# A windowed attention: scores in two parts behind the products with v, half of the output projections among the head pairs, and v's bias on VectorE

## The edit

Five things are done together. (1) A pair of scores is made in two parts, one for each half `h` of the heads, each with its own mask matmuls on half of the columns; the parts come one in each step, behind `mix(n-1)`, where before a whole one came ahead of `turn(n)` in odd steps. (2) The y of blocks 0 and 1 is turned and projected among the steps of blocks 1 and 2 of the same sequence, through the bank `misc`; blocks 2 and 3 stay with the next products. (3) v's bias is added by VectorE into `biased` (the memory of `hn`), and TensorE's bias matmuls go. (4) ScalarE copies turned y ahead of the rounding of a chunk, not behind it. (5) The projections of the first two blocks are added by VectorE at steps 17 and 25, the last two together as before.

```diff
...
         NEXT_NORM, NEXT_TURN = 1, 4
 
-        VALUES_MADE, VALUES_LOW = (3, 5), (5, 7)
+        VALUES_MADE, VALUES_ADDED, VALUES_LOW = (3, 5), (4, 6), (6, 8)
         VECTOR_SUMS = (0, 1, 7, 9)
-        TURNS = {1: (0,), 2: (1,), 3: (2,), 4: (3,), 5: (4,), 6: (5,), 7: (6,), 8: (7,)}
-        PROJECTS = {3: 0, 5: 1, 7: 2, 9: 3}
+        EARLY = 2
+        TURNS = {2: (4,), 3: (5,), 5: (6,), 6: (7,)}
+        PROJECTS = {4: 2, 8: 3}
         CHAIN = 4 * BPS
 
         def keys(blk):
@@ -420,7 +421,6 @@
 
                 dve.memset(v_high[:, :, :, DH:VW], 1.0).then_inc(ones, 1)
                 dve.memset(v_low[:, :, :, DH:VW], 0.0).then_inc(ones, 1)
-                dve.memset(one_row[:, :], 1.0).then_inc(ones, 1)
 
                 def rows_norm(b):
 
@@ -431,12 +431,14 @@
                     dve.tensor_tensor(hn[:, :, :], hn[:, :, :],
                                       g.stat.rr[:, blks].unsqueeze(2).broadcast_to([P, BPS, D]), ALU.mult).then_inc(normed, 1)
 
-                def add_proj(b, first):
-                    if first:
+                def add_proj(b, blk):
+
+                    if blk == 0:
                         dve.wait_ge(u_made, 3)
-                    dve.wait_ge(projected, b * BPS + BPS)
-                    at = g.u[:, bass.DynSlice(b * BPS, BPS), :]
-                    dve.tensor_tensor(at, misc[:, :].rearrange("p (i d) -> p i d", d=D), at, ALU.add).then_inc(added, 1)
+                    n = 1 if blk < EARLY else BPS - EARLY
+                    dve.wait_ge(projected, b * BPS + blk + n)
+                    at = g.u[:, bass.DynSlice(b * BPS + blk, n), :]
+                    dve.tensor_tensor(at, misc[:, 0:n * D].rearrange("p (i d) -> p i d", d=D), at, ALU.add).then_inc(added, 1)
 
                 def rope(b, tail):
 
@@ -456,14 +458,22 @@
                                 dve.wait_ge(rope_summed, b * NCH + k)
                             at = rope_a[:, k % ROPES, :]
                             dve.tensor_tensor(at, at, rope_b[:, k % ROPES, :], ALU.add).then_inc(rope_summed, 1)
-                        if k in VALUES_LOW:
-                            h = VALUES_LOW.index(k)
+                        if k in VALUES_ADDED:
+                            h = VALUES_ADDED.index(k)
+                            dve.wait_ge(v_made, b * 2 + h + 1)
+                            if h:
+                                dve.wait_ge(v_parted, b * 2 + h)
+                            for j in range(2):
+                                last = dve.tensor_tensor(biased[:, j], v_banks[h][:, j * KVH * DH:(j + 1) * KVH * DH].rearrange("p (h e) -> p h e", e=DH),
+                                                         c.row_bv.rearrange("p (h e) -> p h e", e=DH), ALU.add)
+                            last.then_inc(v_added, 1)
+                        if k + 1 in VALUES_LOW:
+                            h = VALUES_LOW.index(k + 1)
                             dve.wait_ge(v_rounded, b * 2 + h + 1)
-                            at = (slice(None), slice(2 * h, 2 * h + 2), slice(None), slice(0, DH))
-                            dve.tensor_tensor(v_low[at], v_banks[h][:, :].rearrange("p (j h e) -> p j h e", j=2, e=DH), v_high[at],
+                            dve.tensor_tensor(v_low[:, 2 * h:2 * h + 2, :, 0:DH], biased, v_high[:, 2 * h:2 * h + 2, :, 0:DH],
                                               ALU.subtract).then_inc(v_parted, 1)
                     if tail is not None:
-                        add_proj(tail, True)
+                        add_proj(tail, EARLY)
 
                 def pairs(b, last):
                     n_link = [0]
@@ -477,7 +487,7 @@
 
                         blk, pr = divmod(n, PAIRS)
                         k, half = divmod(pr, 2)
-                        dve.wait_ge(scored, b * NM + n // 2 + 1)
+                        dve.wait_ge(scored, b * NP + 2 * (n // 2) + 2)
                         w = keys(blk)
                         at = neg[:, blk, 4 * k + half:4 * k + 4:2]
                         dve.tensor_reduce(at, scores[n % 4][:, 0:2 * w].rearrange("p (h k) -> p h k", h=2),
@@ -530,6 +540,8 @@
                             sink_terms(n // PAIRS)
                         if n > PAIRS and n % PAIRS == 1:
                             scales(n // PAIRS - 1)
+                        if n > 2 * PAIRS and n < NP and n % PAIRS == 1 and n // PAIRS - 2 < EARLY:
+                            add_proj(b, n // PAIRS - 2)
                         if n == NEXT_NORM and not last:
                             rows_norm(b + 1)
                     assert n_link[0] == CHAIN, n_link[0]
@@ -540,7 +552,7 @@
                     pairs(b, False)
                     rope(b + 1, b)
                 pairs(NB - 1, True)
-                add_proj(NB - 1, False)
+                add_proj(NB - 1, EARLY)
 
             @block.sync
             def _(sp):
@@ -592,27 +604,27 @@
                     act.wait_ge(y_turned, b * 2 * BPS + j + 1)
                     if j % 2 == 0 and j:
                         act.wait_ge(projected, b * BPS + j // 2)
-                    act.activation(yT[:, 4 * (j % 2):4 * (j % 2) + 4, :], av[:, :].rearrange("p (j q) -> p j q", q=P),
+                    src = misc if j < 2 * EARLY else av
+                    act.activation(yT[:, 4 * (j % 2):4 * (j % 2) + 4, :], src[:, :].rearrange("p (j q) -> p j q", q=P),
                                    ACT.Copy).then_inc(yT_ready, 1)
 
                 def round_values(b, h, tail):
-                    act.wait_ge(v_made, b * 2 + h + 1)
+                    act.wait_ge(v_added, b * 2 + h + 1)
                     if tail is not None:
                         act.wait_ge(mixed, b * NP)
-                    act.activation(v_high[:, 2 * h:2 * h + 2, :, 0:DH], v_banks[h][:, :].rearrange("p (j h e) -> p j h e", j=2, e=DH),
-                                   ACT.Copy).then_inc(v_rounded, 1)
+                    act.activation(v_high[:, 2 * h:2 * h + 2, :, 0:DH], biased, ACT.Copy).then_inc(v_rounded, 1)
 
                 def round_chunks(b, tail):
 
                     for k in range(NCH):
+                        if tail is not None:
+                            for j in TURNS.get(k, ()):
+                                copy_y(tail, j)
                         act.wait_ge(rope_summed, b * NCH + k + 1)
                         dst = k_high[:, k, :] if k < KCH else q_high[:, k - KCH, :]
                         act.activation(dst, rope_a[:, k % ROPES, :], ACT.Copy).then_inc(rope_rounded, 1)
-                        if k in VALUES_MADE:
-                            round_values(b, VALUES_MADE.index(k), tail)
-                        if tail is not None:
-                            for j in TURNS.get(k, ()):
-                                copy_y(tail, j)
+                        if k in VALUES_ADDED:
+                            round_values(b, VALUES_ADDED.index(k), tail)
 
                 def pairs(b, last):
                     def exps(n):
@@ -649,6 +661,9 @@
                             round_probs(n - 1)
                         if n and n % PAIRS == 0:
                             exp_sinks(n // PAIRS - 1)
+                        j = n % PAIRS - 5
+                        if n > PAIRS and n < NP and j in (0, 1) and n // PAIRS - 1 < EARLY:
+                            copy_y(b, 2 * (n // PAIRS - 1) + j)
                         if n == NEXT_TURN + 1 and not last:
                             scale_rows(b + 1)
 
@@ -659,7 +674,7 @@
                     pairs(b, False)
                     round_chunks(b + 1, b)
                 pairs(NB - 1, True)
-                for j in range(2 * BPS):
+                for j in range(2 * EARLY, 2 * BPS):
                     copy_y(NB - 1, j)
 
             @block.tensor
@@ -678,15 +693,19 @@
                         pe.wait_ge(y_ready, b * BPS + blk + 1)
                     if j:
                         pe.wait_ge(yT_ready, b * 2 * BPS + j)
+                    if j % 2 == 0 and 0 < j <= 2 * EARLY:
+                        pe.wait_ge(added, b * (EARLY + 1) + j // 2)
+                    dst = misc if j < 2 * EARLY else av
                     for q in range(4):
                         ch = 4 * (j % 2) + q
-                        last = pe.transpose(av[:, q * P:(q + 1) * P], y[:, blk, 2 * ch:2 * ch + 2, :].rearrange("p h e -> p (h e)"), ident)
+                        last = pe.transpose(dst[:, q * P:(q + 1) * P], y[:, blk, 2 * ch:2 * ch + 2, :].rearrange("p h e -> p (h e)"), ident)
                     last.then_inc(y_turned, 1)
 
                 def project(b, blk):
                     pe.wait_ge(yT_ready, b * 2 * BPS + 2 * blk + 2)
+                    at = max(blk - EARLY, 0)
                     for ch in range(QCH):
-                        last = pe.matmul(misc[:, blk * D:(blk + 1) * D], yT[:, ch, :], g.w_proj[:, ch, :], start=ch == 0, stop=ch == QCH - 1)
+                        last = pe.matmul(misc[:, at * D:(at + 1) * D], yT[:, ch, :], g.w_proj[:, ch, :], start=ch == 0, stop=ch == QCH - 1)
```

(57 more changed lines are left out.)

## The program it belongs to

```python
B, T, D = (4, 512, 128)        # in the kernel: NB = 4 sequences of SEQ = 512 rows
H, KV, DH = (16, 4, 64)
WINDOW = 128
h = _rmsnorm(x, attn_norm_w)
qkv = h @ qkv_w + qkv_b
...
q = _apply_rope(q, sin, cos)
k = _apply_rope(k, sin, cos)
...
logits = jnp.einsum('bhqd,bhkd->bhqk', q, k) / math.sqrt(DH)
mask = (j > i) | (i - j > WINDOW)
logits = jnp.where(mask, -jnp.inf, logits)
lse = jax.nn.logsumexp(logits, axis=-1, keepdims=True)
denom_log = jnp.logaddexp(lse, attn_sink.reshape(1, H, 1, 1))
attn = jnp.exp(logits - denom_log)
y = jnp.einsum('bhqk,bhkd->bhqd', attn, v)
x = x + (y.reshape(...) @ proj_w + proj_b)
```

## Where the time went without the edit

| what | value |
| --- | --- |
| median time of 3 runs | 1840.33 us (1839.35 to 1841.98) |
| profiled execution | 1839.82 us, span 1838.0 us |
| TensorE matmul busy | 1242.5 us (68%) |
| VectorE busy | 1158.0 us (63%) |
| ScalarE busy | 824.6 us (45%) |
| GpSimd busy | 695.7 us (38%) |
| probabilities' exponentials, ScalarE, line 627 | 200.0 us, 512 times, mean 446 ns |
| row maxima, VectorE, line 483 | 156.5 us, 256 times, mean 615 ns |
| low parts of the probabilities, VectorE, line 490 | 158.5 us, 256 times, mean 619 ns |
| first stretch of products between two sequences, TensorE | from 123.70 to 164.49 us |
| bias row of v in that stretch, TensorE, line 715 | 1.12 us for two matmuls, twice |
| turn of half a y block there, TensorE, line 683 | 0.60 us, eight times |

### One profiled run, no edit

How to read it: one execution, slowest core, us unless ns; L and a number is a source line. 1 busy time by engine, 2 the same in 40 slices (tenths; PEclk the granted TensorE clock), 3 DMA queues, 4 the chain that set the end, 5 groups by cost and what they waited for, 6 DMA issues and landing times. The chain is left out here.

```text
span 1838.0 us, 34798 instructions
## 1 busy us (share of the span) xinstructions
PE 1242.5 (68%) x10657; PEld 848.7 (46%) x10740; DVE 1158.0 (63%) x2988; ACT 824.6 (45%) x1985; POOL 695.7 (38%) x746
## 2 busy tenths in 40 slices
PE   3787878885278717877777766687888875378700
PEld 1455545555156504646464542455555554266400
DVE  4775848583945437878788745866758573755422
ACT  1554647373244304656565531545546462345300
POOL 1523141410077656363634003422231410177475
PEclk9899999997589957989898977899999996599955
DMA  4400000000034711000000000000000000034712
GB/s 120 151 1 2 1 1 2 1 2 24 0 83 100 75 42 24 13 23 11 23 11 12 1 0 1 1 1 2 1 2 1 1 1 24 11 96 99 71 50 64
DMA packets 59888, 52.91 MB, mean 29 GB/s; under 512 B 13426, under 2 KB 51956, under 8 KB 59764
## 3 DMA queue, kind: packets, MB, share of 16 engines
q0 software_dynamic: 10240, 20.99, 7.2%
q1 hardware_dynamic: 47588, 29.16, 5.4%
q10 hardware_dynamic: 1936, 1.07, 0.2%
HBM read 33.36 MB, written 15.73 MB: 27 GB/s over the span
## 5 line engine op out<-in xcount | busy, mean ns | idle before, releaser
L627 ACT ACTIVATE f_probs<-bank,f_neg_max 128x256 f32<-128x256 f32 (+1 forms) x512 | 200.0, 446 | 45.6 <-DVE f_neg_max L483 38.1
L572 POOL TENSOR_TENSOR f_y<-f_raw,f_scale 128x1024 f32<-128x1024 f32 x32 | 60.9, 1903 | 419.5 <-DVE f_scale L519 419.5
L1094 POOL DMA_INDIRECT f_tile_rows<-rows,f_tile_tokens x192 | 184.1, 959 | 51.6 <-issue 49.7
L490 DVE TENSOR_TENSOR f_p_low<-bank,f_p_high 128x512 f16<-128x512 f32 (+1 forms) x256 | 158.5, 619 | 67.9 <-ACT f_p_high L642 67.3
L642 ACT ACTIVATE f_p_high<-bank 128x512 f16<-128x512 f32 (+1 forms) x256 | 140.1, 547 | 98.3 <-PE bank L763 98.2
L780 PE MATMUL bank<-f_v_low,f_p_high 128*128 128x65 f16 x896 | 109.6, 195 | 80.7 <-DVE f_p_low L490 79.8
L483 DVE TENSOR_REDUCE f_neg_max<-bank 128x2 f32<-128x512 f32 (+1 forms) x256 | 156.5, 615 | 10.1 <-PE bank L747 10.0
L763 PE MATMUL bank<-const,f_probs 128*128 128x128 f32 x896 | 154.0, 289 | 8.5 <-ACT f_probs L627 8.5
L1178 DVE COPY f_tile_actT<-bank 128x128 f32<-128x128 f32 x192 | 56.0, 291 | 138.3 <-PE bank L1142 137.6
L448 DVE SCALAR_TENSOR_TENSOR f_rope_a<-bank,qk_bias,const 128x512 f32<-128x512 f32 x80 | 59.8, 748 | 121.6 <-PE bank L697 121.6
L780 PEld LDWEIGHTS bank<-f_v_low,f_p_high 128*128 128x128 f16 x896 | 82.7, 97 | 113.8 <-DVE f_p_low L490 106.5
(11 more groups left out here) (300 smaller groups left out, 3676.7 us busy)
## 6 DMA issues: line engine op xcount, KB each, us to landing
expert_rows<-f_tile_y SPq DMA_DIRECT2D x192, 64.0 KB
w_up<-in_L_ffn_W_up SPq DMA_DIRECT2D x2, 2048.0 KB, 12.0
f_tile_rows<-rows,f_tile_tokens POOLq DMA_INDIRECT x192, 2.7
rows<-f_rms_rows SPq DMA_DIRECT2D x8, 256.0 KB, 2.6
l_own_a<-l_dup SPq DMA_DIRECT2D x16, 128.0 KB, 2.4
l_fetched_rows<-expert_rows,l_slots POOLq DMA_INDIRECT x64, 2.5
f_c_rows<-expert_rows,route_slot POOLq DMA_INDIRECT x64, 2.5
out_dram<-x SPq DMA_DIRECT2D x1, 1024.0 KB, 5.1
```

The lines of the kernel that those rows point to most:

```text
L490: dve.tensor_tensor(p_low[:, n % 2, 0:m // P, :], turned[n % 2][:, 0:m].rearrange("p (j q) -> p j q", q=P), p_high[:, n % 2, 0:m // P, :], ...
L572: pool.tensor_tensor(y[:, blk, :, :], raw[:, blk % 2, :, 0:DH], scale[:, blk % 2, :].unsqueeze(2).broadcast_to([P, HEADS, DH]), ALU.mult). ...
L627: last = act.activation(probs[:, n % 2, h, 0:w], scores[n % 4][:, h * w:(h + 1) * w], ACT.Exp, bias=neg[:, blk, col:col + 1])
L1094: pool.indirect_dma_start(out=rows[:, j, :], out_offset=None, in_=g.rows_dram, in_offset=bass.IndirectOffsetOnAxis(ap=idx[:, j:j + 1], axi ...
```

## A guess before measuring

In later blocks no engine is full and a loop of waits sets the pace. Costs and gains, 73 + 14 + 16 - 81 - 19 - 3, came to 0, so 1841 us was predicted, range 1810 to 1872 us.

## Timing with the edit

The edit cost 2.1% of the run time.

The changed kernel takes 1877.4 us (median of 4 runs, 1876.51 to 1880.82) against 1839.84 us before: a ratio of 1.0206, with a 95% interval of 1.0189 to 1.0224. It is 37.6 us slower. The profiled execution has a span of 1879.0 us against 1838.0 us.

The account below looks back on a forecast made before the run.

Parts of the forecast that it names:

- a balance of costs among the head pairs and gains between the sequences: Whole kernel: losses of 73, 14 and 16 us against gains of 81, 19 and 3 us, summing to 0.
- The mechanism: Later blocks: a score's second part ends just before its row maximum, which stands ahead of low parts the next product needs.
- The term for the first blocks: First block of each sequence: the change adds some 14 us in all, given without a working.
- the cost of cutting a score in two: TensorE's scores: two halves take 1.29 us, the same as a whole score, so no added cost.
- The loop of the later blocks: Later blocks: two steps take about 4.4 us instead of 3.73, 0.65 more; 3 us a block, 73 us over 24 blocks.
- the early turns and projections: Turning and projecting y among the steps: costs some 16 us, half hidden in the new gaps.
- The gains: Outside the blocks' steps: 81 us between sequences, 19 us in the final tails, 3 us in the first products.
- Between the sequences: Six stretches between sequences: TensorE loses about 8 us of work and most copy waits, VectorE bounds near 27 us; 81 us gained.
- the tails: The two final tails, half as long: 19 us gained.
- the first products: The two first products: taking v's bias off TensorE gains 3 us.
- The other side: Later blocks: maximum ready sooner than the loop says, steps lose only 1.5 us a block, about 1805 us; faster by over 0.2%: 0.42.

## Review

### Why the prediction was wrong

The prediction said 1841 us, a balance of costs among the head pairs and gains between the sequences, and 1877.4 us was measured. The mechanism held in the later blocks. The term for the first blocks was much too small, and the cost of cutting a score in two was put at nothing.

**Main cause of the slowdown: the half scores in their new place.** The change makes the scores in two halves behind the product with v, so that the second half comes only just before VectorE's row maximum reads it. With the whole scores put back ahead of the turn of the probabilities and all the rest of the change kept, the kernel took 1789.87 us. The scores thus cost 87.5 us, and the rest of the change gives 50 us. Of the 87.5, 62 are the place (with both halves put back ahead of the turn 1815.48 us) and 25.6 the cut. And of the place nearly all is lateness: with both halves behind the product but complete one step earlier the kernel took 1821.08 us. (Against both halves ahead of the turn, the later blocks took 5.0 us less there and the first blocks 13.6 more.)

**The loop of the later blocks: the waits right, one term 0.2 us short.** The prediction held that the second half of a score would end just before its maximum, that this maximum stands ahead of the low parts in VectorE's order, and that two steps would take 4.4 us instead of 3.73 (its terms add up to 4.44, 0.71 more and not the 0.65 that it went on with). The trace has 4.59. For the later blocks it forecast 73 us with the scores alone, and the kernel before with only the scores changed took 74.3 us more there; with the early turns and projections it forecast 89, and the trace has 92.7, of which these turns and projections are 18.4. That these sums came so close is partly luck: two steps lost 0.86 us and not 0.65, but the last two steps of each sequence, which have no score left to make, lost nothing (from one copy of av to the next 2.92 us before and 2.91 after). The Trainium skill ("PSUM — Partial Sum Buffer", section "Engine vs sequencer instructions") calls the queues of ScalarE, VectorE and GpSimd strictly first in, first out; the trace agrees, as low parts whose inputs were there at 132.37 us started only at 133.73, behind a maximum for which VectorE had stood idle for 1.77 us. Putting the maximum behind the low parts gave back 42 us and not all, since the exponentials that need it then held up the high parts in ScalarE's queue, which waited 1.53 us.

**What a half score costs: missed.** The prediction gave two halves the 1.29 us of a whole score, so it put the cut at nothing. A whole score took 1.29 us and two halves 1.50 us, with the same columns, so each of 128 scores costs 0.21 us more, 27 us, and 25.6 us were measured for the cut. This is also nearly what the loop was short by. Each half starts with mask matmuls on the full 128 rows and goes on with matmuls on 64 rows, so there are twice as many changes between the two shapes. The Trainium skill ("TensorEngine Tiling (Array Packing)", section "Key Properties") says that changing the tiling mode drains TensorE. The traces agree: from the last matmul on 64 rows to the next on 128 rows pass 0.20 us where the same matmuls follow each other every 0.11 us, and the way back costs about as much. The extra mask instructions cost nothing beside this, since two masks of 256 columns start 0.11 us apart and two of 512 columns 0.22.

**The first blocks: the step that failed.** A first block is the first 128 rows of a sequence, from its first row maximum to the scaling of its y. The prediction put "some 14 us" on the eight of them, without a working, and the trace has 45.8 us, from 139.5 to 185.3 us. These 32 us are most of the 36.4 us by which the prediction missed. The runs divide the 45.8. With whole scores ahead of the turn and the rest of the change kept, first blocks took 148.5 us, so 9.1 us come without the scores. With the halves in that place they took 155.8, so the cut costs 7.3. With both halves behind the product but complete one step earlier they took 169.4, so the stand behind the products costs 13.6. The lateness of the second half costs the remaining 15.8.

Two things in them were not seen. First, the products with the weights ended sooner, and so the load of ScalarE's exponential table, 1.28 us, came to stand behind the start of the first maximum in four of the eight first blocks, where before it was over by then; TensorE waited up to 3.15 us for the first probabilities. The Trainium skill ("ScalarE: Activation LUTs", section "What ACT_TABLE_LOAD costs") gives about 1283 ns for the load, as measured here. Second, the granted clock of TensorE was at its lower level, 1.2 GHz, for 110.0 us of the eight first blocks, against 37.3 before. In the run with whole scores ahead, the first block of the last sequence runs the same instructions in both stages; in the one it was at the full clock throughout, in the other it had 6.83 us at the lower level and took 1.70 us longer. At that price the further 72.7 us at the lower level cost some 18 us of the 45.8, an estimate; it cuts across the division above. The blocks that lost the most, 7.8 and 7.9 us, are those of the last sequences, which have no table load and no row norm within them: 14.23 us at the full clock before, 22.13 at 0.61 of it after, and 16.89 at the full clock with only the scores changed. What lets the clock fall in one of these kernels and not in another stays open.

**The gains: right but for the smallest.** Between the sequences the prediction had 81 us, and the trace has 82.8; for the tails 19, and the trace 16.6. (The items that it took off TensorE add up to about 8.6 us and not 8, which changes nothing, as it let VectorE bound the stretch near 27 us; the trace has 26.2 for each, with VectorE busy for 21.9.) One small gain was not there: for the first products the prediction had 3 us, and the trace has a loss of 1.4. VectorE's subtraction for the low part of v took 0.68 us before, reading the bank. Reading `biased`, it took 1.64 us in both first products, while an instruction of GpSimd was under way when it started, and what follows it on VectorE came 0.96 us later (55.00 and not 54.04 us, the first maximum 59.34 and not 58.37). So taking the bias matmuls off TensorE brought nothing there.

**The other side.** The prediction's way to a faster kernel was that the maximum is ready sooner than its loop said. The trace shows the opposite, 4.59 us and not 4.4. Its nearly even chances of faster and slower came from two sums near 100 us that cancelled, so a small term could tip the balance. The first blocks were wrong by 32 us, and without that the time would have been some 1845 us.

### What to carry to other kernels

When work is moved later on one engine, look for the first instruction that reads it on every other engine, and for what stands behind that one in its queue: if the moved work itself waits for anything there, a loop closes, and its length is the new pace. A loop worked out from the rows of a steady stretch held within 5%; work out the first and last steps too, with what stands only there, such as a table load or a stretch at the lower clock. Work cut in two costs more than the whole where each part changes the shape of the matmuls again. A change of several parts is best timed part by part: here all parts but one gave 50 us, and the one took 87.5.

### What the runs showed of the hardware

A score cut in two halves with the same columns took 1.50 us and not 1.29 us, where each half has its own mask matmuls on 128 rows ahead of matmuls on 64 rows; each change between the two kinds delayed the next matmul by about 0.1 us.

After TensorE had stood idle from about 166.2 to 169.3 us, its granted clock was at half of full speed from 168.9 until 179.1 us; in the same block of the kernel before, the half level lasted from about 164.3 to 167.7 us, after an idle time of 2.14 us. The length of the wait alone does not settle it: in the changed kernel's fourth sequence the half level lasted 17.1 us after a wait of 1.73 us, and with whole scores ahead the same first block had a wait of 1.94 and 1.95 us in its two stages, the clock staying full in the first and at half for 6.8 us in the second.

The load of the exponential's table took 1.28 us, and the whole change of table 1.31: ScalarE's last rounding ended at 167.26 us, the load began at 167.28, and the first exponential at 168.57.

VectorE's subtraction for v's low part, 128 x 512 elements, took 0.68 us each of 16 times with its fp32 input in a bank. With that input in `biased` it took 1.64 to 1.67 us the ten times that an instruction of GpSimd was under way at its start, and 0.68 us the six times that none was.
